# Self attention: later transposed maxima, score and value products an eighth of a step later

### What does this kernel compute?

```python
hn = _layernorm(x, ln1_g, ln1_b)
q, k, v = ...            # hn @ w + b, split into 16 heads of width 8
scores = jnp.einsum('bhqd,bhkd->bhqk', q, k) / jnp.sqrt(8.0)
attn = jax.nn.softmax(scores, axis=-1)
o = jnp.einsum('bhqk,bhkd->bhqd', attn, v)
x = x + (o @ wo + bo)
...                      # then a layer norm, a router and 8 experts of width 512
```

### What was edited?

The transposed maxima go from 0.08 to 0.15 of a step. The score products, eight per unit, go from 0.395 and on to 0.52 and on, with 0.125 between them as before; so four instead of five fall into the unit's own step and four instead of three into the next. The value products are moved by 0.125 in the same way. Nothing else is changed.

```diff
                 if 2 <= i <= 17:
-                    streams.append((maxima(i - 2), [0.08]))
+                    streams.append((maxima(i - 2), [0.15]))
                     scores[i], values[i] = third(i - 2), fourth(i - 2)
-                    streams.append((islice(scores[i], 5), [0.395 + 0.125 * n for n in range(5)]))
-                    streams.append((islice(values[i], 3), [0.675, 0.8, 0.925]))
+                    streams.append((islice(scores[i], 4), [0.52 + 0.125 * n for n in range(4)]))
+                    streams.append((islice(values[i], 2), [0.8, 0.925]))
                 if i >= 3:
                     streams.append((scores[i - 1], [0.02 + 0.125 * n for n in range(4)]))
-                    streams.append((values[i - 1], [0.05, 0.175, 0.3, 0.425, 0.485, 0.505]))
+                    streams.append((values[i - 1], [0.05, 0.175, 0.3, 0.425, 0.55, 0.61, 0.63]))
```

### What did one profiled run look like?

One profiled execution on the slowest core, in us unless ns is written; L12 is line 12 of the kernel. 1 busy time (PEld: TensorE's weight loads), 2 busy tenths in 40 slices (PEclk: granted clock), 3 DMA queues, 4 the chain that ended last, 5 costly groups with the idle time before them and its releaser, 6 DMA issues.

```text
span 1094.4 us, 15338 instructions
## 1 busy us (share of the span) xinstructions
PE 882.8 (81%) x5674; PEld 486.7 (44%) x5674; DVE 607.0 (55%) x1629; ACT 407.8 (37%) x702; POOL 226.6 (21%) x228
## 2 busy tenths in 40 slices
PE   4688875987767878399599889876889888887988
PEld 2334453654423434267266333432333334344766
DVE  4455573434555443444553354547788877773644
ACT  2334423333232222011232233332766666555333
POOL 1100051325061102325231000011010000300454
PEclk7799897998987766689699799995999999899899
DMA  9900001222148000220102000030313031202130
GB/s 279 312 28 1 1 30 48 71 82 73 29 132 240 24 4 23 60 79 25 59 2 84 1 1 1 1 97 19 98 40 98 21 97 40 71 9 73 35 105 14
DMA packets 52193, 68.62 MB, mean 63 GB/s; under 512 B 7854, under 2 KB 34606, under 8 KB 51432
## 3 DMA queue, kind: packets, MB, share of 16 engines
q1 hardware_dynamic: 46808, 58.34, 17.5%
q0 software_dynamic: 5312, 9.29, 2.7%
HBM read 46.89 MB, written 31.65 MB: 72 GB/s over the span
## 4 chain that ended last, share of the span: by engine, by line
PE 54%; DVE 22%; issue 9%; DMA 5%; POOL 4%; ACT 3%; SPq 2%; POOLq 0%; DVEq 0%; ACTq 0%
PE PS L182 46%; DVE KB L2004 6%; DVE KB L1606 2%; PE PS L660 2%; DVE Ht L1520 2%; POOL RB L2305 1%; DVE st L1507 1%; POOL d L2295 1%; PE PS L1128 1%; DMA RB<-d 1%; DVE ON L1673 1%; POOL dbuf L2225 1%; POOL ve L2198 1%; DVE OT L1648 1%; SPq L2367 1%
## 5 line engine op out<-in xcount | busy, mean ns | idle before, releaser
L2004 DVE TENSOR_REDUCE KB<-PS 128x2 fp32r<-128x1024 f32 x128 | 154.4, 1221 | 32.9 <-PE PS L182 31.4
L1278 ACT ACTIVATE PT<-PS 77x512 f32<-77x512 f32 x192 | 98.2, 591 | 168.9 <-PE PS L182 168.9
L182 PE MATMUL PS<-CX 32*77 32x512 f32 (+2 forms) x896 | 125.6, 572 | 18.1 <-DVE OT L1648 6.8
L2198 POOL TENSOR_TENSOR ve<-ve,nh 128x4 f32<-128x4 f32 x40 | 41.7, 1043 | 424.9 <-DVE ve L1515 424.7
L1606 DVE TENSOR_REDUCE KB<-PS 128x16 fp32r<-128x1232 f32 x48 | 69.1, 1440 | 76.0 <-PE PS L182 76.0
L1434 ACT ACTIVATE PT<-PS 128x1024 f32<-128x1024 f32 x74 | 75.6, 1024 | 47.3 <-PE PS L182 46.4
L182 PE MATMUL PS<-RA,RB 128*128 x152 | 84.8, 642 | 8.7 <-issue 3.7
L182 PE MATMUL PS<-QB,KB 64*128 64x512 f32 x256 | 60.2, 467 | 27.7 <-DVE KB L2004 22.7
L182 PEld LDWEIGHTS PS<-CX 32*128 32x128 f32 (+1 forms) x896 | 49.2, 194 | 61.5 <-issue 15.8
L182 PE MATMUL PS<-KB,QB 64*128 64x512 f32 x256 | 65.7, 514 | 6.4 <-DVE KB L2004 4.7
L182 PE MATMUL PS<-PT,VB 77*32 77x512 f32 x384 | 55.7, 655 | 8.1 <-DVE KB L1606 6.5
(11 more groups left out here) (308 smaller groups left out, 1549.7 us busy)
## 6 DMA issues: line engine op xcount, KB each, us to landing
QB<-zq SPq DMA_DIRECT2D x16, 256.0 KB, 2.7
KB<-zk SPq DMA_DIRECT2D x64, 64.0 KB, 2.5
d<-d SPq DMA_DIRECT2D x2, 1472.0 KB, 10.2
dbuf<-in_c_fill SPq DMA_DIRECT2D x1, 2580.0 KB, 20.2
RB<-d SPq DMA_DIRECT2D x10, 256.0 KB, 3.1
o<-CX SPq DMA_DIRECT2D x10, 256.0 KB, 2.4
RA<-in_l_w SPq DMA_DIRECT2D x1, 2304.0 KB, 10.8
RB<-d SPq DMA_DIRECT2D x4, 514.0 KB, 4.4
```

Of the source, the lines that this page charges most:

```text
L182: return e.matmul(o, l, r, start=first, stop=last, skip_group_check=True)
L1278: e.activation(slot[s][0:NK, :], PS[0:NK, 4 + j, :], ACT.Exp, bias=0.0, scale=a.scale).then_inc(*expd(i, r, j))
L2004: e.tensor_reduce(o, PS[:, k:k + 2, :], AX, ALU.max).then_inc(*rmax("s", s, t, p2))
L2198: e.tensor_tensor(ve[:, 8 * par + 4:8 * par + 8], ve[:, 8 * par:8 * par + 4], nh[:, :], ALU.pow).then_inc(*rstd(*key))
```

### What were the times without the change?

| | before |
|---|---|
| median of 3 runs | 1095.74 us (1094.39 to 1098.06) |
| profiled execution, own time | 1096.14 us |
| its span in the trace | 1094.4 us |
| granted TensorE clock, mean | 0.884 |
| TensorE busy | 882.8 us, 81% |
| VectorE busy | 607.0 us, 55% |
| ScalarE busy | 407.8 us, 37% |
| self attention, 765 to 1011 us, per stretch of 15 to 16 us | TensorE 13.13, VectorE 11.43, ScalarE 9.56 us |

### Faster or slower?

Change in run time: +0.59%.

| | before | after |
|---|---|---|
| median, 12 runs each | 1097.95 us (1092.89 to 1103.18) | 1103.10 us (1098.08 to 1108.59) |
| ratio to before, 95% interval | | 1.0059 (1.0034 to 1.0083) |
| span of the profiled execution | 1094.4 us | 1105.2 us |

The account below looks back on a forecast made before the run. No engine full: TensorE and VectorE hand each other PSUM bank pairs, beside the maxima's round trip through the row loads. Gains 3.1 + 1.0, costs 1.0 and 0.5, net 2.6 us less: 1093 us, range 1086 to 1100.

Parts of the forecast that it names:

- the round trip gets 0.85 us more a step: Overlapped steps of the last self attention: more slack from transposed maxima to first score product, winning 2.2 to 4.0 us.
- the transposes win 1 us: Same overlapped steps: transposes of the maxima come further behind the last reduction, an estimated gain of 1 us.
- In three steps the copies of the next batch stand ahead of the row loads: SyncE's queue: copies at 0.14 now precede the maxima; most can go early, costing 0.3 us each, 1 us in all.
- The drain is 0.5 us longer: End of the attention: the last maxima come one score product later, costing about 0.5 us.
- The strongest way to the other side: Copy and routing steps: maxima wait for bank and queue, 1.86 us over six steps, about 1107 us; slower by over 0.3%: 0.21.

### Why was the prediction wrong?

The prediction was 1093 us, 2.6 us less than before; the kernel became 0.59% slower (interval 0.34 to 0.83%), 1103.1 us. The main cause is the place of the transposed maxima: at 0.15 they stand behind work that holds PSUM bank 6, ScalarE and SyncE's queue. With them put back to 0.08 of a step and the later score and value products kept, the kernel took 1089.0 us, 0.9923 of the time before (0.9896 to 0.9951); so moving the maxima to 0.15 cost 14 us of 1103, and moving the products won 0.8%. The granted clock is not the cause: among the executions with a mean clock of 0.893 or 0.894 the changed kernel took 1098.1 to 1102.0 us, the kernel before 1089.8 to 1092.0 and the one such execution with the products alone moved 1084.4.

- *What is gained: the round trip gets 0.85 us more a step, which takes away 2.2 to 4.0 us of waits on the row loads, and the transposes win 1 us.* In the changed kernel this step failed: matmuls waited 5.8 us for the row loads, after 2.2 before. In 12 of the 16 units the copy of the maxima starts 1.03 us after the transpose, behind an exponential on ScalarE, where it was 0.46 us before, so the loads go out later. The transposes, which should win 1 us, held TensorE for 3.4 us in the three steps with a projection. With the products alone moved, the direction held and the size did not: no score product of the overlapped steps waited for the row loads, the stage became 6.1 us shorter in the traces, and the time fell by 0.77%. TensorE's waits on the reductions, which the term did not count, fell too, from 21.7 to 11.5 us; in the changed kernel, where the rows came late, they fell to 12.2, so rows in time cannot be the only reason, and no run separates what else is.
- *In three steps the copies of the next batch stand ahead of the row loads, 0.3 us each, 1 us in all.* This step of the sum failed. With the maxima early in these three steps alone, they took 4.3 us less in the traces, and the kernel 1096.7 us in place of 1103.1. Less than a third of the 1.8 us lost in each of the second and third step was the queue, which was the thing counted: with the copies alone moved away, these steps went from 18.2 to 17.7 us, not to 16.4. The larger part was the transpose itself. It takes bank 6 of PSUM, which the projection ahead of it had just filled, and TensorE stood for 1.13 us until ScalarE and VectorE had read that.
- *Nothing was put in the sum for the steps with an output product.* That was an omission of the same size. At 0.15 the copy of the maxima out of bank 6 stands on ScalarE behind an exponential of 1.02 us, and the output product at 0.16, which takes the same bank, held TensorE for 1.06 us in each of three steps. With the maxima early in these steps and in the routing steps alone the kernel took 1094.9 us; in the traces the three steps gave back 1.33, 1.33 and 2.18 us and the drain 1.46 us. Of the 2.18 us, 0.83 go with a lower clock (0.89) in the changed kernel's profile.
- *The drain is 0.5 us longer.* It was 2.6 us longer in the changed kernel. Of this 1.2 us came with the later products (15.9 us against 14.7 with the products alone), the rest with the maxima, which then came behind the last routing products.
- *The strongest way to the other side: the maxima wait for a bank and for the queue in the three copy steps and in the routing steps, 1.86 us each with nothing won, 1107 us.* This named the mechanism, and for the copy steps the place. The other half it put in the wrong steps: of the routing steps, one was 0.3 us shorter than before at the same clock, and the loss stood in the steps with an output product and in the drain. It cost more than the 11.2 us named, 14 us by the medians, and the time ended lower since the products won back 8. It should have been in the sum: what stood at 0.14 and 0.16 was in the schedule, and every holder of bank 6 was in the code.

The Trainium skill, page "PSUM — Partial Sum Buffer", section "PSUM bank collisions raise a hardware error", tells to guard PSUM with semaphores by bank (and quadrant), not by address. The traces show what such a guard costs: the maxima need 128 columns of 16 partitions, and still wait 1.13 us for the whole bank. No run here let two engines meet in one bank.

It is the order that matters, not the lateness: at 0.135 in place of 0.15 the maxima came ahead of the work at 0.14 and of the score product at 0.145, and the kernel took 1086.4 us, 0.9916 of before (0.9883 to 0.9948).

The traces of the attention are only 9.8 us apart (263.1 in the changed kernel against 253.3 with the products alone), less than the 14 us by the medians. A part of that is the clock: in the one with the products alone it was 0.85 to 0.96 in four steps, in the changed kernel 0.89 in one. An estimate from steps at a clock of 1.00, with those five taken from other runs of this case, is that the later maxima cost 4.1 us in the three steps with a projection, 4.0 in the three with an output product, 1.5 in the drain and 3.5 in the steps with neither, 13.1 us in all. In the last group the late copy acts through the row loads: in step 4 a score product waits 0.7 us for them in the changed kernel, as it did before (0.8), and none does with the products alone. Open stays what a bank of their own for the maxima would do, which would test the bank without changing the order; it was not tried.

### What carries over to other kernels?

Before a short operation is moved in a static schedule, list who holds its PSUM bank just ahead of the new place and who wants it just behind, and what stands in each engine's queue there; a transpose of 0.28 us held TensorE for 1.1 us because of its neighbours. Price the move by the steps in which the neighbours occur, not by the mean step. And test the halves of a change apart: here one half was worth 0.8% and the other lost 1.4%. Before the lengths of two steps are compared, the granted clock of each has to be read.

### What was not expected of the hardware?

TensorE's granted clock fell in single steps of most profiles, and not in the same ones: step 5 had 0.88 before and 1.00 after, step 16 had 1.00 before and 0.89 after. The largest fall was in the drain. The clock was 1.00 there in the kernels before and after, but in the run with the maxima early in steps 3, 7 and 11 it fell to 0.50, the lower of its two levels (1.2 of 2.4 GHz), after 5 us with TensorE busy for 3.57 (stretch, length, busy times, clock, DMA share, GB/s):

```profile
987.00:992.00 5.00, 3.57 (x36) 1.46 (x38) 0.00 (x0) 3.43 (x5) 0.00 (x0) 0.93 0.19 56
992.00:997.00 5.00, 5.00 (x28) 2.55 (x20) 0.76 (x2) 2.50 (x4) 0.00 (x0) 0.50 0.45 156
```

This drain took 21.6 us, against 17.3 in the changed kernel, which has the same order there. In the run with the copies to DRAM moved to 0.3 the drain had a clock of 0.64 and 0.63 in two stretches of 7 us and took 21.4 us. The changed kernel had 3.58 us of 5 busy at the same place and kept 1.00, so these runs do not show what makes it fall; a single profile of this stage should be read step by step, with the clock of each step, and not by its sum.
